# First attention: the query projection moved between the two halves of the first tile's turning of probabilities

## The edit

The function that projected values and queries becomes two. The value projection stays in its place, behind the weighted sums, and no longer waits for the normalised rows. The query projection, with that wait and with the signal qv_done, is issued between the two halves of the turning of the first tile, ahead of that half's wait for the emptied buffer.

```diff
--- before.py
+++ after.py
@@ -648,13 +648,15 @@
                     pe.transpose(ps_p[:, u * P:(u + 1) * P], xn[:, u, :], ident[:, :])
                 pe.matmul(ps_p[:, GT:2 * GT], w["wk"][:, :], ctxT[:, g, :], start=True, stop=True).then_inc(xk_done, 1)
 
-            def proj_qv(G, g):
-                pe.wait_ge(xnT_ready, G + 1)
+            def proj_v(G, g):
                 pe.wait_ge(kb_ready, G + 1)
                 for b in range(4):
                     for e in range(2):
                         pe.matmul(ps_p[e * S:(e + 1) * S, GT + b * S:GT + (b + 1) * S],
                                   ctxT[:, g, b * S:(b + 1) * S], w["wv"][:, e * S:(e + 1) * S], start=True, stop=True)
+
+            def proj_q(G):
+                pe.wait_ge(xnT_ready, G + 1)
                 pe.matmul(ps_p[:, 0:GT], w["wq"][:, :], xnT[:, :], start=True, stop=True).then_inc(qv_done, 1)
 
             def scores(i, g):
@@ -677,10 +679,12 @@
                                          start=False, stop=True, skip_group_check=True, tile_position=(rows.start, q.start))
                 last.then_inc(s_done, 1)
 
-            def turn(i, u):
+            def turn(i, u, between=None):
 
                 pe.wait_ge(p_ready, 2 * i + u + 1)
                 for half in range(2):
+                    if half == 1 and between is not None:
+                        proj_q(between)
                     if u == 0 and half == 1 and needed(i):
                         pe.wait_ge(both_ready, i)
                     if u == 1:
@@ -711,7 +715,8 @@
             pe.wait_ge(O.made, 2)
             proj_xk(0, 0, 0)
             pe.wait_ge(O.qk_loaded, 16 * len(O.qk))
-            proj_qv(0, 0)
+            proj_v(0, 0)
+            proj_q(0)
             O.bias_matmul(pe)
             pe.wait_ge(O.made, O.MASKS_MADE)
 
@@ -732,7 +737,7 @@
                         K.rank_matmuls(pe, rank_ps, RANKED.index(i), CHUNKS[RANKED.index(i)])
                     weighted(i - 1, 1, 1 - k)
                 if within(i + 1, NG):
-                    proj_qv(i + 1, 1 - k)
+                    proj_v(i + 1, 1 - k)
                 if routed:
                     pe.wait_ge(K.kept, r + 1)
                     for v in range(2):
@@ -744,7 +749,7 @@
                         last = pe.transpose(ps_t[:, 4 + u, :], ao[:, u, :, :].rearrange("p h d -> p (h d)"), ident[:, :])
                     last.then_inc(aoT_done, 1)
                 if within(i, NG):
-                    turn(i, 0)
+                    turn(i, 0, between=i + 1 if within(i + 1, NG) else None)
                 if routed:
                     pe.wait_ge(both_ready, i)
                     if r == 0:
```

## The program it belongs to

```python
def _L0_xattn_ref(q, k, v, padding_mask, Wq, bq, Wk, bk, Wv, bv, Wo, bo, is_causal):
    ...
    qh, kh, vh = (proj(q, Wq, bq), proj(k, Wk, bk), proj(v, Wv, bv))
    corr = jnp.einsum('bhqd,bhkd->bhqk', qh, kh) / math.sqrt(D)
    corr = jnp.where(padding_mask[:, None, :, None] == 0, jnp.float32(-1000000000.0), corr)
    ...
    prob = jax.nn.softmax(corr, axis=-1)
    hidden = jnp.einsum('bhqk,bhkd->bhqd', prob, vh)
    hidden = hidden.transpose(0, 2, 1, 3).reshape(b, s, H * D)
    return hidden @ Wo.T + bo

x = x + _L0_xattn_ref(_layernorm(x), ctx_1024, ctx_1024, mask_BxS2_ik0, ...)
x = x + _L0_ffn_ref(_layernorm(x), ...)      # 16 experts, top 2
x = x + _L1_xattn_ref(_layernorm(x), ...)    # 2 heads of 64
x = x + _L1_ffn_ref(_layernorm(x), ...)      # 8 experts, top 1
```

## Where the time went without the edit

| | |
|---|---|
| median of three runs | 915.38 us (915.32 to 915.47) |
| the profiled execution's own time | 918.31 us |
| its span in the profile | 916.7 us |
| busy over the span: PE, DVE, ACT, POOL | 803.6, 657.4, 576.0, 511.4 us |
| query projection, PE matmul L658 | 64 instructions, median 483 ns |
| turning of the probabilities, PE matmul L689 | 512 instructions, 77.3 us |

### One profiled run, no edit

The page is one execution under the profiler, slowest core; times in us unless marked ns, Lnnn a source line. Parts: engine busy times, 40 slices in busy tenths (PEclk is TensorE's granted clock), DMA queues, the critical chain, the costliest instruction groups (busy, mean ns, idle before and its releaser), DMA issues. The chain is left out here.

```text
span 916.7 us, 27594 instructions
## 1 busy us (share of the span) xinstructions
PE 803.6 (88%) x9492; PEld 666.7 (73%) x9492; DVE 657.4 (72%) x2180; ACT 576.0 (63%) x1341; POOL 511.4 (56%) x626
## 2 busy tenths in 40 slices
PE   4999999999999889999971878878859999799996
PEld 2777777777777668999970555555538989689996
DVE  6699888888888746797443789999854676345554
ACT  4788889888898455666651777777746642133332
POOL 5043456565655677344347777777000666647777
PEclk9899999999999689999995899999978999989999
DMA  6110111121212845544432223233031224254431
GB/s 231 44 37 26 40 58 62 59 64 58 63 58 74 253 136 172 172 140 135 125 94 75 78 79 84 78 79 82 22 127 42 93 96 150 98 187 145 144 110 47
DMA packets 76069, 89.75 MB, mean 98 GB/s; under 512 B 23824, under 2 KB 60181, under 8 KB 75568
## 3 DMA queue, kind: packets, MB, share of 16 engines
q1 hardware_dynamic: 60544, 55.96, 20.4%
q0 software_dynamic: 14592, 32.01, 10.8%
q10 hardware_dynamic: 816, 0.26, 0.1%
HBM read 50.47 MB, written 34.03 MB: 92 GB/s over the span
## 5 line engine op out<-in xcount | busy, mean ns | idle before, releaser
L847 POOL DMA_INDIRECT a_got<-f_rows_out,f_pos_out x128 | 123.3, 963 | 41.6 <-issue 35.7
L1254 POOL DMA_INDIRECT f_rows_in<-f_xn_all,f_pos_i x96 | 93.8, 978 | 30.7 <-issue 25.6
L2045 POOL DMA_INDIRECT out<-f1e_y,f1e_ids x72 | 76.9, 1068 | 34.6 <-DVE f1e_y L2085 19.5
L1254 POOL DMA_INDIRECT f_rows_in<-f1r_xn_all,f_pos_i x60 | 57.6, 960 | 58.5 <-DVEq L1325 34.1
L1898 ACT ACTIVATE f0e_hT<-f0e_ps_h,f0e_w 128x256 f32<-128x256 f32 (+1 forms) x160 | 63.7, 449 | 37.8 <-PE f0e_ps_h L1956 37.6
L689 PE MATMUL a_ps_t<-ident,a_pr 128*128 128x128 f32 x512 | 77.3, 287 | 10.3 <-ACT a_both L626 6.0
L444 DVE TENSOR_REDUCE a_mx<-a_ps_s 128x16 f32<-128x1024 f32 x64 | 77.5, 1211 | 10.2 <-PE a_ps_s L676 10.2
L587 ACT ACTIVATE a_prT<-a_ps_t 128x512 f32<-128x512 f32 x128 | 69.5, 594 | 18.7 <-PE a_ps_t L689 18.7
L689 PEld LDWEIGHTS a_ps_t<-ident,a_pr 128*128 128x128 f32 x512 | 57.0, 144 | 32.5 <-ACT a_pr L580 19.2
L452 DVE TENSOR_TENSOR a_pr<-a_ps_s,a_mx 128x1024 f32<-128x1024 f32 x64 | 78.3, 1224 | 2.2
L1956 PE MATMUL f0e_ps_h<-f0e_xT,f0e_w 128*128 128x256 f32 (+1 forms) x320 | 77.5, 365 | 2.2 <-ACT f0e_xT L1866 1.2
(11 more groups left out here) (363 smaller groups left out, 2043.8 us busy)
## 6 DMA issues: line engine op xcount, KB each, us to landing
f1e_x<-f_rows_in SPq DMA_DIRECT2D x32, 272.0 KB, 2.7
f0e_x<-f_rows_in SPq DMA_DIRECT2D x64, 128.0 KB, 2.1
f_rows_out<-f0e_y SPq DMA_DIRECT2D x64, 128.0 KB, 2.0
f_w<-in_f_w SPq DMA_DIRECT2D x16, 257.0 KB
ctxT<-in_ctxT SPq DMA_DIRECT2D x32, 128.0 KB, 2.2
a_ctxT<-in_ctxT SPq DMA_DIRECT2D x32, 128.0 KB
a_kx<-a_kb SPq DMA_DIRECT2D x126, 32.0 KB
x_sb<-in_x SPq DMA_DIRECT2D x3, 1024.0 KB, 6.8
```

The costliest lines, as they stand in the source:

```text
L847: pool.indirect_dma_start(got[:, n, k, :], None, N.rows_out[:, :], bass.IndirectOffsetOnAxis(ap=N.pos_out[:, k, t:t + 1], axis=0)).then_in ...
L1254: pool.indirect_dma_start(N.rows_in, bass.IndirectOffsetOnAxis(ap=N.pos_i[:, k, t:t + 1], axis=0), self.row(t), None).then_inc(self.sent, 16)
L2045: pool.indirect_dma_start(rows_of_out, bass.IndirectOffsetOnAxis(ap=ids[:, n, u:u + 1], axis=0), y[:, n, u, :], None, bounds_check=B * S - ...
```

## On the chip

The kernel now needs 0.87% more time.

The changed kernel takes 923.42 us (median; 922.85 to 924.85) where the kernel before takes 915.42 us (median of four, one run more than at the start): a ratio of 1.0087 with a 95% interval of 1.0072 to 1.0102, 8.0 us slower.

The account below looks back on a forecast made before the run. The prediction took each first-attention pass as one ring through PE and ACT, 8.94 us long. 17 usual passes at 0.23 us (3.9 us) plus 0.8 us for the others made 4.7 us slower: 920.1 us, between 914.3 and 924.5.

Parts of the forecast that it names:

- The forecast loss: First attention: 3.9 us from 17 usual passes at 0.23 us each, plus 0.8 us for the other passes of 31; sum 4.7 us.
- ACT takes values and queries in order behind the signal, so its copy starts about 0.5 us later: First attention, usual pass: ACT's copy of the values moves from 159.16 to about 159.68 us, 0.5 us later.
- That delay reaches PE through the next exponential, 0.23 us per pass: First attention: ACT's exponential ends later, so the second tile's turning starts at about 163.1 us, not 162.87: 0.23 us per pass.
- The second half of the first tile's turning starts 0.1 us later on PE: First attention: the query projection in PE's gap lasts until about 159.45 us, so the second half starts 0.1 us later.
- The place that it left gives nothing back: First attention: the projection's old place gains the turning nothing; its first half still waits for the exponential ending at 158.27 us.
- Where the exponential is late more is lost, where PE is late nothing: Passes outside the usual 17 of 31: late exponential narrows the gap and loses more, late PE costs nothing; 0.8 us together.

## Review

### Why the prediction was right in direction and range, and where its steps missed

The main cause: ACT copies the projected values and queries out behind one signal, and the query projection, which raises it, was put 0.5 us later than ACT needs it. ACT waits 0.40 us in a usual pass, empties the projection buffer late, and PE stands still for 0.22 us until it may write the next rows' transposes there. Over four passes that stretch on PE grew by 0.76 us, more than the 0.32 us that PE's new order gained. With PE's order left as before and nothing but that signal raised later, the kernel took 928.55 us against 915.03 us; with the projection one step earlier, ahead of both halves of the turning, ACT's wait was gone and the kernel took 912.95 us. The change itself took 923.42 us, 8.0 us more than before.

- **Slower, 920.1 us, between 914.3 and 924.5.** Direction and range held. The forecast loss was 4.7 us, the measured one 8.0.
- **ACT takes values and queries in order behind the signal, so its copy starts about 0.5 us later.** Right, and it is the cause. The copy of the values moved from 0.49 to 1.00 us behind the start of ACT's copy of the attention output.
- **That delay reaches PE through the next exponential, 0.23 us per pass.** Wrong in the way. The size, near to the measured wait of 0.22 us, came from slack behind that exponential, and that it is near is luck. The exponential ended 0.24 us before the turning that was said to wait for it. When ACT used its wait for another copy, so that the exponential came as early as before the change, the kernel was no faster (925.42 us). The way is the buffer: the queries are out at 163.87 us, and PE's transposes into that buffer start at 164.02 us after a wait of 0.22 us. The prediction looked for a consumer of ACT's results and not for the next writer of the buffer that ACT empties.
- **The second half of the first tile's turning starts 0.1 us later on PE.** In the usual pass it didn't: it starts 0.93 us behind the first half, 0.92 us in the trace of before. The projection was put at 0.54 us of PE; in the gap it took 0.44 us (161.94 to 162.38).
- **The place that it left gives nothing back.** Wrong. The first half does wait for the exponential as said, and starts only 0.08 us earlier behind the second tile's turning (4.39 us against 4.47). But the attention output's transposes had stood behind the projection, and the second half waits for ACT's copy of them. That copy now starts 4.52 us behind the second tile's turning, not 4.74, and PE is through with the second half 0.12 us earlier (5.85 us against 5.97 until its next matmuls). With the 0.22 us of wait and 0.02 us behind it a usual pass lost 0.12 us, not 0.23.
- **Where the exponential is late more is lost, where PE is late nothing.** Right. The pass with the late exponential lost 0.38 us (8.94 to 9.32): there PE is through with the second half 0.13 us later as well. In the pass where PE is late (9.48 us before) the time from turning to turning fell by 0.07 us. Over the 27 steady passes the loss is 3.7 us (250.01 against 246.27), not far from the forecast 4.7 for all 31. That the sum comes near is in part luck: the gain on PE was left out of it, and the path of the loss was another.
- **What the sum left out: the opening.** In the first three groups PE and ACT aren't both full, and the projection used to run while ACT was busy on its own. Behind half a turning it has to wait for an exponential first. In the two passes behind the first copy of the output that costs 1.1 us (17.94 us against 16.82 and 16.81 in two traces of before). Until that copy it is 0.82 us against the second of these traces, which has the same granted clock there; against the first, with a lower clock, the changed kernel is 0.34 us ahead (32.65 and 32.99 us). With the 3.74 us this makes 5.7 us of the 6.7 us that lie between the second trace of before and that of after (914.6 and 921.3 us). The remaining 1.0 us is the last two passes (1.9 us longer) and all that follows (0.9 us shorter), and two traces of the same kernel differ by as much. Whether the change has a part in it stays open, and so does the 1.3 us between those traces' difference and that of the medians.

Two runs show the two effects over the same 27 passes. Moving the projection to where its signal is still in time gains 4.35 us (241.92 against 246.27). A late signal alone costs 8.68 us (254.95). Their sum is a loss of 4.33 us, and the change lost 3.74. So moving the projection was worth time on PE, and a signal that came too late took more than that away.

A signal of their own for the values would let ACT copy them while PE still projects the queries. That wasn't tried, and neither was a PSUM bank of its own for each; here values and queries share one. The Trainium skill, "PSUM — Partial Sum Buffer", section "PSUM bank collisions raise a hardware error", states that two engines may not use one bank in the same 32 partitions at a time, even at different columns. No run here shows that. By that rule the kernel would have to keep the copy of the values and the projection of the queries apart as long as they share a bank, whatever signal each has.

### What to carry to other kernels

An idle gap on the busiest engine is filled for nothing only if what is moved into it has no consumer that is as busy: look at who waits for the moved result, and at who writes next into the buffer which that consumer empties. Here moving 0.44 us of work across four more transposes cost 0.40 us of ACT's time per pass and made the kernel 8.0 us slower, while the same work one step earlier made it 2 us faster than before. And look at what stands behind the old place: here it was the output's transposes, which came 0.2 us earlier and paid for part of the loss. And a pass that repeats 31 times has an opening in which other things are late: cost that separately.

### What was not expected

- Raising one signal so late that the copies behind it start 0.5 us later, with no instruction moved on any engine, cost 13 us, 1.3%: 0.32 us in each of 27 passes (8.68 us in all), and 1.1 us in the two passes ahead of them (17.88 us against 16.82). Where the rest of the 13 us lies isn't shown.
- PE's wait for the query copy appears as "issue" on the weight load in the changed kernel's timeline (0.22 us at 163.99) and under its true name, ACT a_qx, on the matmul with the late signal (0.16 us at 166.31). A wait named issue that recurs at one line deserves a look at the semaphores there.
- Two executions of the same kernel differed by 1.5 us in the last two passes of the first attention: 32 matmuls of the weighted sums took 1.90 us in one, 1.30 and 1.11 us in the other. After 240 us at a granted clock of 1.00 (2.4 GHz) with PE busy 232.1 us of them, the clock had fallen to 0.50 (1.2 GHz) there. In the first execution it was still 0.50 from 311 to 315 us, in the second it was 0.88 from 311 to 314 us: PE came back to the upper level at different moments.
